# Second attention: a separate order of steps for each engine

**Trace summary.** One profiled execution on the slowest core, in us unless ns is written; L12 is line 12 of the kernel. 1 busy time (PEld: TensorE's weight loads), 2 busy tenths in 40 slices (PEclk: granted clock), 3 DMA queues, 4 the chain that ended last, 5 costly groups with the idle time before them and its releaser, 6 DMA issues. The chain is left out here.

```text
span 3047.0 us, 35132 instructions
## 1 busy us (share of the span) xinstructions
PE 2766.7 (91%) x13440; PEld 1720.9 (56%) x13440; DVE 1726.7 (57%) x3223; ACT 1064.3 (35%) x1937; POOL 931.9 (31%) x905
## 2 busy tenths in 40 slices
PE   5888887998999999999999995799999998779997
PEld 3555554565456455555555564466666666656665
DVE  4665662224766765766764224788888885543223
ACT  1344344112434444345334110344443433312222
POOL 3212211001322322322221001366666667433004
PEclk8899999998999999999999996899999999879998
DMA  4122131004000000000000100000000001052223
GB/s 132 24 48 45 21 62 56 0 1 136 0 1 1 1 1 1 1 1 1 1 14 0 67 1 28 14 15 15 14 12 15 15 15 34 7 201 94 64 65 99
DMA packets 53366, 100.64 MB, mean 33 GB/s; under 512 B 10128, under 2 KB 34832, under 8 KB 52048
## 3 DMA queue, kind: packets, MB, share of 16 engines
q1 hardware_dynamic: 49608, 88.94, 10.3%
q0 software_dynamic: 3072, 8.39, 0.9%
q10 hardware_dynamic: 520, 1.07, 0.2%
HBM read 54.32 MB, written 18.61 MB: 24 GB/s over the span
## 5 line engine op out<-in xcount | busy, mean ns | idle before, releaser
L1168 PE MATMUL ps<-back 128*128 128x512 f32 x576 | 292.1, 598 | 26.3 <-ACT back L1208 25.4
L1203 ACT ACTIVATE back<-ps,front 128x128 f32<-128x128 f32 (+7 forms) x256 | 189.3, 740 | 245.6 <-DVE front L1243 245.2
L825 DVE TENSOR_REDUCE front<-ps 128x1 f32<-128x512 f32 (+3 forms) x384 | 197.9, 553 | 119.3 <-PE ps L681 88.6
L1208 ACT ACTIVATE back<-ps 128x512 f32<-128x512 f32 x288 | 171.3, 595 | 206.0 <-PE ps L1159 205.9
L1287 POOL TENSOR_SCALAR back<-back,front 128x128 f32<-128x128 f32 (+5 forms) x192 | 143.6, 748 | 290.8 <-DVE front L1254 282.5
L1159 PEld LDWEIGHTS ps<-front,back 128*128 128x128 f32 x1152 | 142.4, 141 | 112.7 <-issue 87.1
L786 ACT ACTIVATE back<-ps 128x1024 f32<-128x1024 f32 (+1 forms) x192 | 149.8, 809 | 141.8 <-PE ps L703 141.1
L1243 DVE TENSOR_REDUCE front<-ps 128x1 f32<-128x128 f32 (+7 forms) x256 | 194.1, 758 | 8.8
L1279 POOL TENSOR_TENSOR back<-back 128x512 f32<-128x512 f32 x72 | 91.5, 1270 | 332.8 <-DVE back L1236 332.6
L1821 DVE TENSOR_TENSOR_SCAN back<-ps,back 128x512 f32<-128x512 f32 x128 | 155.8, 1218 | 44.4 <-PE ps L1645 44.4
L1159 PE MATMUL ps<-front,back 128*128 128x128 f32 x1152 | 174.1, 274 | 1.9 <-DVE back L1258 0.9
(11 more groups left out here) (308 smaller groups left out, 5763.6 us busy)
## 6 DMA issues: line engine op xcount, KB each, us to landing
whole<-l_w SPq DMA_DIRECT2D x32, 512.0 KB, 14.3
front<-back SPq DMA_DIRECT2D x128, 64.0 KB, 2.0
rounded<-rounded SPq DMA_DIRECT2D x120, 64.0 KB
rounded<-front SPq DMA_DIRECT2D x120, 64.0 KB
xg<-front SPq DMA_DIRECT2D x1, 6016.0 KB, 32.4
front<-xg SPq DMA_DIRECT2D x47, 128.0 KB, 2.2
yg<-front SPq DMA_DIRECT2D x47, 128.0 KB, 1.7
front<-l_win SPq DMA_DIRECT2D x1, 4640.0 KB, 13.4
```

The source lines that it names most:

```text
L825: e.tensor_reduce(self.nm[u % 2][:, r, t, h:h + 1], self.bank(step)[:, 0:n], AX.X, ALU.max, negate=True).then_inc(D.sem, 1)
L1168: e.matmul(PS[:, 7, :], self.V[:, j, G % 4 * 128:G % 4 * 128 + 128], self.turned(("turn", n, j)), start=(j == 0), stop=(j == qt)).then_inc ...
L1203: e.activation(self.P[n % 2][:, h, :nk], s[:, :nk], ACT.Exp, bias=st[:, 0, h:h + 1], scale=1.0, accum_out=st[:, 1, h:h + 1]).then_inc(A.se ...
L1208: e.activation(self.turned(step), self.bank(step), ACT.Copy).then_inc(A.sem, 1)
```

**Old kernel.**

| what | value |
|---|---|
| profiled execution | 3048.78 us |
| its span in the profile | 3047.0 us |
| TensorE busy (PE) | 2766.7 us, 91% |
| VectorE busy (DVE) | 1726.7 us, 57% |
| ScalarE busy (ACT) | 1064.3 us, 35% |
| GpSimd busy (POOL) | 931.9 us, 31% |
| granted TensorE clock, whole run | 0.951 |

**Task.**

```python
q = _rope((x @ Wq.T).reshape(b, sl, 16, 128)); k = _rope((x @ Wk.T).reshape(b, sl, 4, 128)); v = x @ Wv.T
scores = jnp.einsum('bhsd,bhtd->bhst', q, k) * scale
scores = jnp.where(causal[None, None], scores, -jnp.inf)
attn = jnp.einsum('bhst,bhtd->bhsd', jax.nn.softmax(scores, axis=-1), v)
g = (g_slc + g_swa).transpose(0, 2, 1)[..., None]
out = (g * attn).transpose(0, 2, 1, 3).reshape(b, sl, H * D) @ Wo.T
```

**Modification.** Every engine now has an order of its own. A step gets a time on the slot scale (8 slots a unit, 2 a head) plus an offset that depends on the engine and the kind of step; each engine sorts its own steps by these times. Mask and max, inverse, gate and scaling become separate steps. The numbers come out as follows:

- Turns begin 11.2 slots after the unit's start and are spread over 6 slots (before: 10 and 8); a mul follows its turn by 1.8 slots (before: 2).
- On VectorE inverse and gate of a head stand at 3.1 and 3.5 slots after the head's start, its max at 0.6: they come behind the max of the next head (before: in front of it). The scaling of head 3 stands at 4.5.
- On TensorE projections stand 2.4 slots after their old places and output projections 1.2 in front of them; on VectorE a rotation stands 3.1 slots after the projection's old place.
- On ScalarE the copies of turns and the exps are sorted by time; "o" of a group's first unit, held until the last output projection of the group before in the old list, now stands at 13.8 slots after its unit's start, where that output projection stands at 16.8 on TensorE.
- GpSimd scales in an order of its own too, 0.8 slots after the head's start.

The arithmetic stays the same. Some waits are added because the orders can now differ.

```diff
-        order = self.order = Order()
-        units = self.units = [(G, qt) for G in range(8) for qt in range(8)]
...
-                slot = 8 * n + 10 + 8 * j // (qt + 1)
-                turn[slot] = ("turn", n, j)
-                mul[slot + 2] = ("mul", n, j)
...
+    TURN, SPREAD, MUL = 10.7, 6, 1.7
+
+    LAG = {"pe": {"proj": 2.3, "score": -0.3, "turn": 0.3, "mul": 0.3, "out": -1.2, "v": 0.6},
+           "act": {"v": -0.4, "exp": -0.3, "turn": 0.3, "o": 1},
+           "dve": {"rope": 2.7, "inverse": 0.6, "gated": 1, "end": 2, "sum": -0.2},
+           "pool": {"end": -1.7}}
...
+        p, a, d, g = self.orders = [self.order(k) for k in ("pe", "act", "dve", "pool")]
...
+        def add(t, *step):
+            steps.append((t + lag.get(step[0], 0.0), len(steps), step))
...
+        def proj(t, *part):
+            if pe:
+                add(t, "proj", *part)
+            if dve:
+                add(t + 0.3, "rope", *part)
+            if pool:
+                if part[2] < 0:
+                    add(t + 0.3, "rotated", *part)
+                add(t + 0.3, "rope", *part)
+
+        def out(t, G, i):
+            if pe:
+                add(t, "out", G, i)
+            if dve:
+                add(t + 0.3, "sum", G, i)
...
+        for n, (G, qt) in enumerate(self.units):
+            t = 8 * n
+            for h in range(4):
+                if pe:
+                    add(t + 2 * h, "score", n, h)
+                if dve:
+                    add(t + 2 * h + 0.6, "masked", n, h)
+                    add(t + 2 * h + 0.6, "max", n, h)
+                    add(t + 2 * h + 2.5, "inverse", n, h)
+                    add(t + 2 * h + 2.5, "gated", n, h)
+                if act:
+                    add(t + 2 * h + 1.5, "exp", n, h)
+                if (dve and h == 3) or (pool and h < 3):
+                    add(t + 2 * h + 2.5, "end", n, h)
+            for j in range(qt + 1):
+                x = t + self.TURN + self.SPREAD * j / (qt + 1)
+                if pe or act:
+                    add(x + 0.2, "turn", n, j)
+                if pe:
+                    add(x + 0.3 + self.MUL, "mul", n, j)
+            if act:
+                add(t + self.TURN + self.SPREAD * qt / (qt + 1) + 0.4 + self.MUL, "o", n)
+        for G in range(8):
+            first = 64 * G
+            for i, x in enumerate((12, 14, 16, 18)):
+                out(first + 64 + x, G, 2 * i)
+            for h, x in zip(range(-1, 4), (8, 16, 18, 24, 26)):
+                proj(first + x + 0.1, G, 1, h)
+            for h, x in zip(range(-1, 4), (40, 44, 48, 52, 56)):
+                if G < 7:
+                    proj(first + x + 0.1, G + 1, 0, h)
+        for i in range(8):
+            value(64 * 4 + 12.11 + 0.01 * i, 1, i)
+        return [s for _, _, s in sorted(steps)]
...
                 if n > 1:
                     w.wait_ge(self.products, self.pn["turn", *self.last(n - 2)])
+                    w.wait_ge(self.results, self.dn["inverse", n - 2, h])
...
+                if n > 1:
+                    w.wait_ge(D, self.dn["gated", n - 2, h])
```

More of the change, by code:

```diff
@@ L953, in plan @@
-        turn, mul, beside = {}, {}, {}
-        for n, (G, qt) in enumerate(units):
-            for j in range(qt + 1):
-                slot = 8 * n + 10 + 8 * j // (qt + 1)
-                turn[slot] = ("turn", n, j)
-                mul[slot + 2] = ("mul", n, j)
[L960 to L1015, removed]
@@ L1016, in plan @@
-        p, a, d, g = Tally(), Tally(), Tally(), Tally()
-        self.pn, self.an, self.dn, self.gn = p.at, a.at, d.at, g.at
+        self.units = [(G, qt) for G in range(8) for qt in range(8)]
+        p, a, d, g = self.orders = [self.order(k) for k in ("pe", "act", "dve", "pool")]
+        self.pn, self.an, self.dn, self.gn = [{s: i + 1 for i, s in enumerate(o)} for o in self.orders]
         ring = Slots(3)
         self.slot = {}
-        for step in order.steps:
-            kind = step[0]
-            if kind == "gate":
+        for step in p:
+            if step[0] in ("gate", "v", "turn"):
@@ L1024, in plan @@
                 self.slot[step] = ring.take("a", step)
[L1025 to L1032, removed]
-                self.slot[step] = ring.take("d", ("rope",) + step[1:])
[L1034 to L1060, removed]
-                self.slot[step] = ring.take("d", ("sum",) + step[1:])
-                p.add(*step)
-            elif kind == "sum":
-                d.add(*step)
@@ L1065, in plan @@
[L1065 to L1069, removed]
+            elif step[0] == "proj":
+                self.slot[step] = ring.take("d", ("rope",) + step[1:])
+            elif step[0] == "out":
+                self.slot[step] = ring.take("d", ("sum",) + step[1:])
@@ new lines, in plan, with order, value @@
+        self.turns = [s for s in p if s[0] == "turn"]
+        self.turn_no = {s: i for i, s in enumerate(self.turns)}
+        self.parts = [s for s in d if s[0] == "rope"]
+        self.part_no = {s: i for i, s in enumerate(self.parts)}
+        self.products = net.flag("b_products", len(p))
+        self.activations = net.flag("b_activations", len(a))
+        self.results = net.flag("b_dve_results", len(d))
+        self.pooled = net.flag("b_pool_results", len(g))
+    def order(self, engine):
+        steps, lag = [], self.LAG[engine]
+        pe, act, dve, pool = (engine == k for k in ("pe", "act", "dve", "pool"))
+        def add(t, *step):
[14 more added lines that the diff above has]
+                add(t + 0.3, "sum", G, i)
+        def value(t, b, i):
+            if pe or act:
+                add(t, "v", b, i)
+        if not pool:
+            add(-20, "gate")
+        for i in range(8):
+            value(-19 + 0.1 * i, 0, i)
+        for h in range(-1, 4):
+            proj(-17 + h, 0, 0, h)
+        for n, (G, qt) in enumerate(self.units):
[14 more added lines that the diff above has]
+                x = t + self.TURN + self.SPREAD * j / (qt + 1)
+                if pe or act:
+                    add(x + 0.2, "turn", n, j)
[12 more added lines that the diff above has]
+                    proj(first + x + 0.1, G + 1, 0, h)
+        for i in range(8):
+            value(64 * 4 + 12.11 + 0.01 * i, 1, i)
+        return [s for _, _, s in sorted(steps)]
@@ L1104, in turned @@
     def turned(self, step):
-        return self.PT[self.order.no[step] % 3]
+        return self.PT[self.turn_no[step] % 3]
     def wait_turned(self, w, step):
-        t = self.order.no[step]
+        t = self.turn_no[step]
         if t > 2:
@@ L1115, in pe @@
         w.wait_ge(self.load.arrived, self.load.total)
-        for step in self.order.steps:
+        for step in self.orders[0]:
             kind = step[0]
@@ L1182, in act @@
         PS, A = self.net.PS, self.activations
-        for step in self.order.steps:
+        for step in self.orders[1]:
             kind = step[0]
@@ L1219, in dve @@
         X, D = self.net.X, self.results
-        for step in self.order.steps:
+        for step in self.orders[2]:
             kind = step[0]
@@ L1228, in dve @@
                 dst = self.Kt[G % 2] if h < 0 else self.Q[:, h, :]
-                s, i = self.bank(("proj", G, tt, h)), self.order.no[step]
+                s, i = self.bank(("proj", G, tt, h)), self.part_no[step]
                 tm = self.tmp[i % 2]
@@ L1236, in dve @@
                 e.tensor_tensor(tm[64:128, :], s[0:64, :], self.Ts[0:64, o], ALU.mult).then_inc(D.sem, 1)
-            elif kind == "max":
+            elif kind == "masked":
                 _, n, h = step
@@ L1241, in dve @@
                 e.tensor_tensor(s[:, nk - 128:nk], s[:, nk - 128:nk], self.net.mask, ALU.add).then_inc(D.sem, 1)
+            elif kind == "max":
+                _, n, h = step
+                s, nk = self.score_bank(n, h)
                 w.wait_ge(D, self.dn["masked", n, h])
+                if n > 1:
+                    w.wait_ge(D, self.dn["gated", n - 2, h])
                 e.tensor_reduce(self.st[n % 2][:, 0, h:h + 1], s[:, :nk], AX.X, ALU.max, negate=True).then_inc(D.sem, 1)
+            elif kind == "inverse":
+                _, n, h = step
+                st = self.st[n % 2]
+                w.wait_ge(self.activations, self.an["exp", n, h])
+                if n > 1:
+                    w.wait_ge(D, self.dn["gated", n - 2, h])
+                e.reciprocal(st[:, 2, h:h + 1], st[:, 1, h:h + 1]).then_inc(D.sem, 1)
+            elif kind == "gated":
+                _, n, h = step
+                G, qt = self.units[n]
+                st = self.st[n % 2]
+                w.wait_ge(D, self.dn["inverse", n, h])
+                c = G % 4 * 4 + h
+                if n > 1:
+                    if h < 3:
+                        w.wait_ge(self.pooled, self.gn["end", n - 2, h])
+                    else:
+                        w.wait_ge(D, self.dn["end", n - 2, h])
+                e.tensor_tensor(st[:, 3, h:h + 1], self.G[:, G // 4 * 8 + qt, c:c + 1], st[:, 2, h:h + 1],
```

(27 more changed lines are left out.)

**Outcome.** The changed kernel took 2995.86 us (median of 8 runs, 2994.11 to 3000.19) against 3047.06 us for the kernel before (8 runs, 3044.98 to 3049.25).

A forecast was written before the change was run, and what follows sets the result against it. TensorE was taken to set the time: of 36.3 us of its waits on ScalarE 27 come back, plus 1 from the first group's start, less 3 for new waits, net 25: 3047 - 25 = 3022 us, range 3006 to 3038.

The forecast's parts named there:

- What bounds the stage: In this stage TensorE sets the time, busy 110.07 of 115 us in a middle group, the other engines far less.
- Breaking the loop of max, exp and inverse: On VectorE, putting the next head's max ahead of the inverse waiting for exp ends most TensorE waits on ScalarE, 36.3 us.
- VectorE is nearly full around the third and fourth unit, so a part of the stall stays: In each group the rotation's own time stays on VectorE; so three quarters of 36.3 us come back, 27 us.
- 27 us of waits: TensorE's waits on ScalarE, muls for a turn's copy and scores for a bank: 27 of 36.3 us come back.
- 1 us from the first group's start: At the start of the first group, a further gain of 1 us.
- 3 us for new waits: On ScalarE "o" of a group's first unit stands ahead of exps, awaiting an output projection: half a us in seven groups.
- The ceiling: TensorE's idle time, some 43 to 45 us over eight groups, is nearly all that an order of steps can give back.
- The strongest way to the other side: Blocked "o" holds exps until turns wait, turns in 6 slots outrun three banks: 13 us more, 3060 us; slower 0.07.

**Why the prediction was right in direction and wrong in size.**

**The main cause of the measured outcome** is VectorE's order in two respects. The next head's max no longer stands behind an inverse that waits for exp, and the gate multiplications no longer start while GpSimd adds a rotation. The kernel before with one exchange in its common list, the next head's max ahead of inverse, gate and scaling of head 3, which does both, took 2998.44 us against 3044.44 us; the full change took 2995.86 us against 3047.06 us. Each respect is shown by a pair of runs: with the max ahead, gates held up or written so that they aren't made 3027.17 or 2994.97 us; with gates not held up (54.8 and 52.4 us in all), the max behind or ahead of the wait for exp made 3028.42 or 2998.44 us.

**What bounds the stage: right.** TensorE was forecast to set the time and its idle time to be nearly all that an order can give back. It is busy 114.62 of 115 us in the middle now, where it was 110.07.

**Breaking the loop of max, exp and inverse: right as a mechanism.** The forecast had the next max queued behind an inverse that waits for exp. The inverse's waits for exp fell from 212.3 to 28.8 us, the muls' waits for copies of turned probabilities from 25.4 to 0.3 us, the scores' waits for a bank that exp frees from 10.9 us to none. It isn't enough by itself: with every new place kept and the loop broken, but the gates held up by GpSimd's addition, the kernel took 3027.17 us, 17 us less than before.

**"VectorE is nearly full around the third and fourth unit, so a part of the stall stays": the step that failed.** From this the forecast took back only three quarters of the 36.3 us that muls and scores waited for ScalarE. The fullness was taken as work. Part of it was one-column products held for 1.14 us instead of 0.16 behind GpSimd's 1.27 us addition: 256 gates took 109.6 us before, 68 of them over 1 us each, and 52.9 us after. The row that showed it lay in the timeline of the very stall that the forecast read, between its rotation and its late exp, and wasn't priced; the lines view would have shown a mean of 428 ns for one column. Removing only this from the kernel before, by writing the gate with one tensor input, took it from 3042.53 to 3028.42 us. In the changed kernel it was worth more: 3027.17 us with the gates held up again, 2994.97 us with the same order and gates of one tensor input. So not three quarters of the 36.3 us came back, but 36.0.

**The sum, term by term.** Forecast were 27 us of waits and 1 us from the first group's start, less 3 us for new waits (seven times half a us is 3.5), 25 us. In the stage 36.0 us of these waits came back, 3.3 us of TensorE's other idle time, and 13.9 us of its busy time, for which the sum had no term; the new waits cost nothing. Together that is 53.2 us.

**The ceiling was mis-sized too.** The forecast took 43 to 45 us of idle TensorE as nearly all there was. The whole stage, with its start, had 47.95 us, of which 39.3 came back, and busy time fell by 13.9 us with the same matmuls. The profile counts the tail of the last matmul before a wait as busy. Two rows of the timeline before, of the wait that came ahead of the one the forecast read:

```profile
1117.42 1.02 PE L1150 MATMUL ps<-back 128*128 128x512 f32 x2
...
1119.67 1.12 PE L1168 MATMUL ps<-back 128*128 128x512 f32 x2 [1.23 <-ACT back L1208]
```

The 1.23 us are counted from 1118.44, the end of the score's 1.02 us. Where nothing waits, the next matmul starts 0.86 us after such a score (993.07 to 993.93 in the same trace). So a wait costs its idle time and some 0.16 us of tail, and here the mul behind it was 0.10 us longer than elsewhere (1.12 instead of 1.02) as well. TensorE waited 48 times in the stage before and 21 times after; 27 waits at 0.26 us are some 7 us, an estimate from these rows. The two clock drops that only the trace before has are another 3 us or so: in the first of them four score matmuls took 2.50 us where 1.25 is usual. That leaves some 4 of the 13.9 us open, and no run isolates any of these pieces.

**New waits of 3 us: they cost nothing.** The forecast charged half a us a group for a result copy that now stands in front of exps on ScalarE while it waits for an output projection. It did wait 77.3 us in 7 groups, up to 11.3 us; but it had waited in the kernel before too, 49.9 us in 7 groups, up to 7.1 us. Next to none of it reached TensorE: its waits for ScalarE in the whole stage are 1.0 us. The exps behind it belong to the short second and third units, in a stretch that TensorE fills with output projections of 3.62 us each; that this is why it cost nothing is read from the rows, and no run moved this copy alone.

**The strongest way to the other side** (the blocked result copy holding exps until turns wait, and turns outrunning the three banks, 3060 us) didn't come. But the places of turns and projections weren't the gain either: with all of them kept and VectorE's old order, the kernel took 3069.22 us, 25 us more than before. Why it fell behind the kernel before wasn't isolated. Part can be the late turns, and part that GpSimd's order no longer fitted VectorE's.

**What to carry to other kernels.**

When an engine works through a queue in order, put what others wait for (here the max) ahead of what has to wait itself (here the inverse behind exp); one exchange of two steps gave what a new schedule gave. Before calling an engine full, compare the mean of its smallest instructions with their minimum: a one-column product with a mean of 428 ns and a minimum of 159 is in part waiting, not working. When one engine's order is moved, look at the orders that it feeds as well: both runs that moved VectorE's inverse back in the changed kernel left additions on GpSimd ahead of scalings that were ready, and both were slower than the kernel before (3069.22 and 3140.8 us). How much of that the additions cost was not isolated. Where VectorE and GpSimd work side by side, a small product of two SBUF columns can often be written with one of them as a per-partition scalar, which here was never held up at a width of one column.

**What the runs showed of the hardware.**

- A VectorE tensor_tensor of two SBUF columns that starts during a GpSimd tensor_tensor on SBUF ends with it: 1.14 us instead of 0.16. The same product as tensor_scalar took 211 to 217 ns in all 256 cases in the changed kernel with each rotation in front of the inverse, 77 of which started during such an addition, 54 ns more than the free tensor_tensor and never held up. A reciprocal of one column (0.15 us) and a reduction from PSUM (0.56 us for 128x384) ran beside GpSimd at full speed.
- The freedom of tensor_scalar is one of the narrow case. A VectorE tensor_scalar of 128x896 that started 0.07 us after a GpSimd tensor_scalar of the same width took 1.42 us instead of 0.69 (the changed kernel with VectorE's old order).
- The price of holding up a small instruction is not its length. In the changed kernel 63.1 us more of held-up gates, on an engine that is busy 618.81 of 947.4 us of the stage, made the kernel 31 us slower.
- Both causes are needed for the full time: at the old places free gates alone took 14 us off and the max ahead of the inverse 30 us more; at the new places the max ahead took 42 us off the kernel with VectorE's old order and free gates 31 us more. That either one alone leaves VectorE late in the same stretch was argued from the waits and not tried by itself.
